# Drains in place of VectorE's waits on its own semaphore, in a kernel of state-space layer and mixture of experts

### What does this kernel compute?

```python
x = x + _L0_attn_ref(_layernorm(x), ...)   # (2, 2048, 128): a state-space layer, then GLU and projection
x = x + _L0_ffn_ref(_layernorm(x), ...)    # 14 routed experts (top 2 of 14) and 2 shared ones
...
K = jnp.exp(dtA[:, :, None] * jnp.arange(Lseq))
k = 2.0 * jnp.einsum('hn,hnl->hl', Ceff, K).real
y = irfft(rfft(u, n) * rfft(k, n))[..., :Lseq] + u * D_skip[:, None]
z = glu_W @ gelu(y) + glu_b
out = (a * sigmoid(g)) @ out_W.T + out_b + x
...
gates = softmax(xf @ router_w)
top_v, top_i = top_k(gates, 2)             # normalised, then used as weights of the experts
h = xn * rsqrt(mean(xn * xn) + RMS_EPS) * rw
expert = silu(h @ W1) @ W2
```

### Which lines change?

Every wait of VectorE on its own semaphore becomes a `drain` of VectorE, which holds the next operation until all earlier ones are done. In `chunk_step` one drain stands behind each pair of operations of the two chains, where each chain had its own waits; some operations change places (the sum of the gates `total` goes ahead, the last of the routing chain ahead of the last two of the norm). The semaphore `dve_step` goes. Waits on other engines stay, except VectorE's wait on `x2_ready`, which it counts up itself.

```diff
             def link(ins):
-                steps[0] += 1
-                ins.then_inc(dve_step, 1)
-                dve.wait_ge(dve_step, steps[0])
+                v.drain()
...
             for j in range(1, NC - 1):
-                v.tensor_tensor(m1, lr_b, sv[:, :, :, :, j - 1], ALU.mult).then_inc(dve_step, 1)
-                v.tensor_tensor(m2, li_b, sv[:, ::-1, :, :, j - 1], ALU.mult).then_inc(dve_step, 1)
-                dve.wait_ge(dve_step, steps[0] + 1)
-                steps[0] += 2
+                v.tensor_tensor(m1, lr_b, sv[:, :, :, :, j - 1], ALU.mult)
+                link(v.tensor_tensor(m2, li_b, sv[:, ::-1, :, :, j - 1], ALU.mult))
                 link(v.tensor_tensor(sv[:, :, :, :, j], sv[:, :, :, :, j], m1, ALU.add))
                 link(v.tensor_tensor(sv[:, :, :, :, j], sv[:, :, :, :, j], m2, ALU.add))
...
                 if norm:
                     dve.wait_ge(o_ps, c + 1)
                     v.tensor_tensor(x_sb[:, k], bank[4][:].rearrange("p (i d) -> p i d", i=TILES), x_sb[:, k],
                                     ALU.add).then_inc(x2_ready, 1)
+                v.drain()
                 if routes:
-                    need(a)
...
                 if routes:
-                    need(a)
-                    a = done(v.tensor_tensor(seen[:, :, 1:TILES + 1].rearrange("p e i -> p i e"), oh[:, 0], oh[:, 1], ALU.add))
+                    v.tensor_tensor(seen[:, :, 1:TILES + 1].rearrange("p e i -> p i e"), oh[:, 0], oh[:, 1], ALU.add)
                 if norm:
-                    need(b)
                     v.tensor_scalar(vars2[:, c, 1], mv[:, k, 1], LN_EPS, None, ALU.add)
-                    b = done(v.tensor_scalar(vars2[:, c, 0], mv[:, k, 1], 1.0 + RMS_EPS, RMS_EPS * LN_EPS, ALU.mult, ALU.add))
+                    v.tensor_scalar(vars2[:, c, 0], mv[:, k, 1], 1.0 + RMS_EPS, RMS_EPS * LN_EPS, ALU.mult, ALU.add)
+                v.drain()
...
                 if routes:
-                    need(a)
                     v.tensor_copy(seen[:, :, 0], upto[:, :, TILES]).then_inc(m_ready, 1)
                 if norm:
-                    need(b)
-                    b = done(v.scalar_tensor_tensor(out=tmp, in0=src, scalar=-0.703952253, in1=y0, op0=ALU.mult, op1=ALU.mult))
-                    need(b)
-                    b = done(v.tensor_tensor(tmp, tmp, y0, ALU.mult))
-                    need(b)
-                    b = done(v.scalar_tensor_tensor(out=y0, in0=tmp, scalar=1.68191391, in1=y0, op0=ALU.add, op1=ALU.mult))
+                    v.scalar_tensor_tensor(out=tmp, in0=src, scalar=-0.703952253, in1=y0, op0=ALU.mult, op1=ALU.mult)
+                    v.drain()
+                    v.tensor_tensor(tmp, tmp, y0, ALU.mult)
+                    v.drain()
+                    v.scalar_tensor_tensor(out=y0, in0=tmp, scalar=1.68191391, in1=y0, op0=ALU.add, op1=ALU.mult)
```

More of the change, by code:

```diff
@@ L232, in build_kernel @@
         pool_step = sem("pool_step")
-        dve_step = sem("dve_step")
         act_step = sem("act_step")
@@ L597, in _ @@
             v = nc.vector
-            steps = [0]
             def link(ins):
-                steps[0] += 1
-                ins.then_inc(dve_step, 1)
-                dve.wait_ge(dve_step, steps[0])
+                v.drain()
             v.memset(s_bd[:], 0.0).then_inc(sbd_zero, 1)
@@ L776, in _ @@
             after, nb, cnb, wgt = [x_[:] for x_ in e14]
[L778 to L784, removed]
             def chunk_step(c, r):
@@ L794, in chunk_step @@
                     dve.wait_ge(r_ps, r + 1)
-                    a = done(v.tensor_tensor(lg, bank[1][:, 0:TILES * E].rearrange("p (i e) -> p i e", e=E),
-                                             over_experts(roots[:, r, 1]), ALU.mult))
-                    need(a)
+                    v.tensor_tensor(lg, bank[1][:, 0:TILES * E].rearrange("p (i e) -> p i e", e=E),
+                                    over_experts(roots[:, r, 1]), ALU.mult)
+                    v.drain()
                     for i in range(TILES):
-                        last = v.max(best[:, i, :], lg[:, i, :])
-                    a = done(last)
+                        v.max(best[:, i, :], lg[:, i, :])
                 if norm:
@@ L811, in chunk_step @@
                     for i in range(TILES):
-                        last = v.max_index(which[:, i, :], best[:, i, :], lg[:, i, :])
-                    a = done(last)
+                        v.max_index(which[:, i, :], best[:, i, :], lg[:, i, :])
                 if norm:
-                    dve.wait_ge(x2_ready, c + 1)
                     for i in range(TILES * c, TILES * c + TILES):
-                        last = v.bn_stats(stats[:, i, :], x_sb[:, i, :])
-                    b = done(last)
+                        v.bn_stats(stats[:, i, :], x_sb[:, i, :])
@@ L819, in chunk_step @@
+                v.drain()
                 if routes:
-                    need(a)
                     chosen = which[:, :, 0:2].rearrange("p i k -> p k i").unsqueeze(3).broadcast_to([P, 2, TILES, E])
-                    a = done(v.tensor_tensor(oh, iota_e.unsqueeze(1).unsqueeze(1).broadcast_to([P, 2, TILES, E]), chosen,
-                                             ALU.is_equal))
+                    v.tensor_tensor(oh, iota_e.unsqueeze(1).unsqueeze(1).broadcast_to([P, 2, TILES, E]), chosen, ALU.is_equal)
@@ L824, in chunk_step @@
                 if norm:
-                    need(b)
                     for i in range(TILES * c, TILES * c + TILES):
-                        last = v.bn_aggr(mv[:, i, :], stats[:, i, :])
-                    b = done(last)
+                        v.bn_aggr(mv[:, i, :], stats[:, i, :])
+                v.drain()
                 if routes:
-                    need(a)
-                    a = done(v.tensor_tensor(seen[:, :, 1:TILES + 1].rearrange("p e i -> p i e"), oh[:, 0], oh[:, 1], ALU.add))
+                    v.tensor_tensor(seen[:, :, 1:TILES + 1].rearrange("p e i -> p i e"), oh[:, 0], oh[:, 1], ALU.add)
@@ L832, in chunk_step @@
                 if norm:
-                    need(b)
                     v.tensor_scalar(vars2[:, c, 1], mv[:, k, 1], LN_EPS, None, ALU.add)
-                    b = done(v.tensor_scalar(vars2[:, c, 0], mv[:, k, 1], 1.0 + RMS_EPS, RMS_EPS * LN_EPS, ALU.mult, ALU.add))
+                    v.tensor_scalar(vars2[:, c, 0], mv[:, k, 1], 1.0 + RMS_EPS, RMS_EPS * LN_EPS, ALU.mult, ALU.add)
+                v.drain()
                 if routes:
-                    need(a)
-                    a = done(v.tensor_tensor_scan(upto.rearrange("p e i -> p (e i)"), first.rearrange("p e i -> p (e i)"),
-                                                  seen.rearrange("p e i -> p (e i)"), 0.0, ALU.mult, ALU.add))
+                    v.tensor_tensor_scan(upto.rearrange("p e i -> p (e i)"), first.rearrange("p e i -> p (e i)"),
+                                         seen.rearrange("p e i -> p (e i)"), 0.0, ALU.mult, ALU.add)
@@ L840, in chunk_step @@
                 if norm:
-                    need(b)
-                    b = done(v.tensor_scalar(y0.bitcast(U32), src.bitcast(U32), -0.5, RSQRT_SEED, ALU.mult, ALU.add))
+                    v.tensor_scalar(y0.bitcast(U32), src.bitcast(U32), -0.5, RSQRT_SEED, ALU.mult, ALU.add)
+                v.drain()
                 if routes:
-                    need(a)
                     v.tensor_copy(seen[:, :, 0], upto[:, :, TILES]).then_inc(m_ready, 1)
                 if norm:
-                    need(b)
@@ L855, in chunk_step @@
                     slot = bank[7][:, 0:TILES * E].rearrange("p (i e) -> p i e", e=E).unsqueeze(1).broadcast_to([P, 2, TILES, E])
[L856 to L859, removed]
+                    v.tensor_tensor(sel, oh, slot, ALU.mult)
+                v.drain()
                 if routes:
-                    need(a)
                     with nc.allow_low_precision(reason="the sums are whole numbers"):
@@ L863, in chunk_step @@
                         v.tensor_reduce(pos[:, :, kr], sel, AX.X, ALU.add)
+                    dve.wait_ge(ex_ready, r + 1)
+                    v.tensor_reduce(total[:], gt, AX.X, ALU.add)
                 if norm:
-                    need(b)
-                    b = done(v.tensor_tensor(tmp, tmp, y0, ALU.mult))
+                    v.tensor_tensor(tmp, src, y0, ALU.mult)
+                v.drain()
                 if routes:
-                    dve.wait_ge(ex_ready, r + 1)
-                    a = done(v.tensor_reduce(total[:], gt, AX.X, ALU.add))
+                    v.scalar_tensor_tensor(out=gsum[:], in0=total[:], scalar=1e-9, in1=e2[:], op0=ALU.mult, op1=ALU.add)
@@ L870, in chunk_step @@
                 if norm:
-                    need(b)
-                    b = done(v.tensor_scalar(root, tmp, 0.375, -1.25, ALU.mult, ALU.add))
+                    v.tensor_tensor(tmp, tmp, y0, ALU.mult)
+                v.drain()
                 if routes:
-                    need(a)
```

(22 more changed lines are left out.)

### Where does the old version spend its time?

How to read it: one execution, slowest core, us unless ns; L and a number is a source line. 1 busy time by engine, 2 the same in 40 slices (tenths; PEclk the granted TensorE clock), 3 DMA queues, 4 the chain that set the end, 5 groups by cost and what they waited for, 6 DMA issues and landing times.

```text
span 440.5 us, 9129 instructions
## 1 busy us (share of the span) xinstructions
PE 288.1 (65%) x2806; PEld 255.0 (58%) x2806; DVE 229.8 (52%) x855; ACT 173.9 (39%) x361; POOL 174.2 (40%) x232
## 2 busy tenths in 40 slices
PE   2946647369677267875664679787888796897500
PEld 1945636258455155554554669676778686887400
DVE  7999739961376055645551674143433434434336
ACT  1574714997485235444230214323232323333200
POOL 2791000008006706445667000164646565556500
PEclk9976966759998858688658689899999989999955
DMA  7830266998001101101111011322222232222169
GB/s 172 297 151 1 70 178 177 242 313 230 0 3 36 54 6 44 34 33 39 49 36 56 6 38 51 79 70 74 67 66 76 62 88 71 70 65 73 33 254 318
DMA packets 54575, 41.66 MB, mean 95 GB/s; under 512 B 6247, under 2 KB 50940, under 8 KB 54032
## 3 DMA queue, kind: packets, MB, share of 16 engines
q1 hardware_dynamic: 47552, 29.77, 23.7%
q0 software_dynamic: 4544, 8.47, 6.0%
q10 hardware_dynamic: 2448, 3.03, 2.1%
HBM read 29.14 MB, written 13.02 MB: 96 GB/s over the span
## 4 chain that ended last, share of the span: by engine, by line
DVE 29%; PE 21%; issue 15%; another core or an unknown queue 13%; DVEq 6%; DMA 6%; SPq 6%; ACT 4%; POOLq 0%; POOL 0%; ACTq 0%
DVEq L958 5%; PE bank L1552 3%; SPq L410 2%; PE bank L1563 2%; PE bank L1303 2%; DVE u L692 2%; PE bank L1369 2%; DVE area L976 2%; DMA area<-kp_dram 2%; PE bank L1291 1%; SPq L427 1%; DVE v L959 1%; DVE stats L643 1%; DVE x_sb L995 1%
## 5 line engine op out<-in xcount | busy, mean ns | idle before, releaser
L582 POOL DMA_INDIRECT y_dram<-area,ybi x78 | 77.6, 995 | 100.1 <-DVE area L976 80.6
L576 POOL DMA_INDIRECT xs_dram<-area x64 | 62.5, 977 | 66.6 <-issue 38.7
L959 DVE COPY v<-v 128x512 f32 x84 | 36.5, 434 | 30.8 <-issue 30.8
L1552 PE MATMUL bank<-xn,v 128*128 128x128 f32 x320 | 45.0, 284 | 8.4 <-DVE v L959 5.3
L1552 PEld LDWEIGHTS bank<-xn,v 128*128 128x128 f32 x320 | 39.6, 195 | 11.9 <-issue 8.3
L1563 PE MATMUL bank<-v,xn 128*128 128x128 f32 x312 | 42.6, 280 | 6.0 <-ACT xn L1232 4.9
L1563 PEld LDWEIGHTS bank<-v,xn 128*128 128x128 f32 x312 | 38.6, 195 | 7.1 <-DVE area L976 5.6
L1232 ACT ACTIVATE xn<-bank 128x512 f32<-128x512 f32 x40 | 24.1, 602 | 38.4 <-PE bank L1552 26.9
L975 DVE COPY ybi<-area 128x2 uint32<-128x2 uint32 x39 | 7.0, 179 | 60.1 <-remote 45.9
L1227 ACT COPY xn<-bank 128x256 f32<-128x256 f32 x41 | 15.2, 372 | 39.3 <-remote 19.6
L1463 PE MATMUL bank<-v 128*128 128x128 f32 x160 | 26.5, 320 | 0.0
(11 more groups left out here) (287 smaller groups left out, 650.5 us busy)
## 6 DMA issues: line engine op xcount, KB each, us to landing
area<-kp_dram SPq DMA_DIRECT2D x12, 512.0 KB, 6.9
area<-xs_dram SPq DMA_DIRECT2D x84, 65.0 KB
x_sb<-in_L_attn_x SPq DMA_DIRECT2D x4, 512.0 KB, 8.1
area<-ab_dram SPq DMA_DIRECT2D x2, 1024.0 KB, 5.8
xn<-ab_dram SPq DMA_DIRECT2D x2, 1024.0 KB, 10.5
xn<-kp_dram SPq DMA_DIRECT2D x4, 512.0 KB, 6.8
area<-y_dram SPq DMA_DIRECT2D x4, 512.0 KB, 8.0
area<-y_dram ACTq DMA_DIRECT2D x4, 512.0 KB, 8.6
```

Source lines behind the costliest of these rows:

```text
L576: pool.indirect_dma_start(out=xs_dram.ap(), out_offset=bass.IndirectOffsetOnAxis(ap=pos[:, k, i:i + 1], axis=0), in_=hx[:, i, k, :], in_of ...
L582: pool.indirect_dma_start(out=y_dram.ap(), out_offset=bass.IndirectOffsetOnAxis(ap=ybi[:, z:z + 1].bitcast(U32), axis=0), in_=yb[:, z, :], ...
L959: v.tensor_copy(wc[:, z % STEP], v1_flat.rearrange("p (w m) -> p w m", w=2)[:, :, bass.ds(r, HID)]).then_inc(wc_ready, 1)
L1552: last = mm(bank[2 + p % 2][:, HID * j + P * c:HID * j + P * c + P], wc[:, (2 * p + j) % STEP, 1, P * c:P * c + P], xsT[:, p % 3, P * j:P ...
```

### What were the times without the change?

| | |
|---|---|
| time, median of 3 runs | 440.87 us (440.37 to 441.99) |
| profiled execution: its time, its span | 442.28 us, 440.5 us |
| VectorE busy | 229.8 us (52%), 855 instructions |
| TensorE busy | 288.1 us (65%) |
| ScalarE, GpSimd busy | 173.9 us, 174.2 us |
| chain that ended last, by engine | DVE 29%, PE 21%, issue 15%, unknown queue 13% |

### What was predicted before the run?

VectorE was taken to be on the path that sets the end in the first stage and the eight chunk steps. 440.9 + 4.6 (exposed drains) - 2.0 (idle times) = 443.5 us, range 432 to 452.

### Faster or slower?

Slower: a run takes 1.6% more time than it did.

| | before | after |
|---|---|---|
| time, median (range) | 440.64 us (435.63 to 443.08, 10 runs) | 446.25 us (443.89 to 449.46, 10 runs) |
| ratio | | 1.0156 (95%: 1.0108 to 1.0204) |
| profiled execution, span | 440.5 us | 444.7 us |
| VectorE busy | 229.8 us | 236.3 us |

The change makes the kernel slower, by 5.6 us between the medians and by 4.2 us between the two traces. The interval of the ratio stands for 4.8 to 9.0 us. The profiled execution before was slower than its median (442.28 against 440.64 us), the one after lay at it (446.45 us), so the two traces show less of the loss than the runs.

The account below looks back on a forecast made before the run.

Parts of the forecast that it names:

- A drain costs the same 0.11 us; the scan and the roots are nearly a wash: First stage: a drain costs what an own wait costs, 0.11 us, a few hundredths more or less, so almost no change.
- Even a faster scan is worth nothing, since a DMA ends last behind it: TensorE behind the scan: its third group waits for the scan, its fourth then idles 1.30 us more for a DMA.
- Six exposed drains a chunk, 4.6 us over seven chunks: Chunk steps: about six drains expose a formerly hidden pipe, 0.66 us a chunk, 4.6 us added straight onto the path.
- Idle times of 6.1 us, of which I credit a third: VectorE idle before three lines, charged to its own results: 1.5, 2.2 and 2.4 us; 2 us credited as gain.
- The way to 434 us: Strongest opposite case: drains end those idle times and their like on neighbouring lines; about 10 us go, 3 us are lost.

### Why was the prediction right in time and wrong in its reasons?

It said 443.5 us, 432 to 452 us, and rather slower than faster. It measured 446.25 us against 440.64 us. Direction and range held, and by luck: a loss of 2.6 us was forecast and 5.6 us were measured, the term that was to make the loss, the chunk steps, made none, and the one that was called a wash made nearly all of it.

**The main cause.** The loss is made in the first stage, ahead of the chunk steps, and the scan is the largest part of it. With drains everywhere but in the chunk steps the kernel took 445.48 us against 440.78 us (ratio 1.0112, 1.0063 to 1.0161); with drains in the chunk steps alone 440.68 us against 440.78 us (0.9975, 0.9937 to 1.0013). The scan's drains alone brought 4.0 us (444.48 against 440.46 us), and all drains but the scan's 3.0 us (443.50 against 440.46 us). The two make 7.0 us, more than the 5.6 us between the medians and within the interval of the whole change (4.8 to 9.0 us); the runs do not divide it more finely. Outside the first stage only 0.3 us are seen: the eight last sums of the kernel, which have drains too, took 11.03 us instead of 10.70 us.

**"A drain costs the same 0.11 us; the scan and the roots are nearly a wash": the step that failed.** An operation behind an own wait started 0.41 us after its predecessor, one that had nothing new to wait for 0.30 us after it, one behind a drain 0.45 to 0.46 us after it. A drain thus costs about 0.15 us, not 0.11; the prediction had allowed a few hundredths. The larger mistake was to count one drain for each wait at equal worth. In the scan the first sum waited for the first product only, which was two operations back, and that wait was free; the drain in its place waits for both products and costs its full 0.15 us. A step went from 1.42 us (65.55 to 66.97 before) to 1.67 us (67.17 to 68.84 after): 0.15 us for the drain in place of the free wait and 0.05 us for each of the two others. 14 steps make 3.5 us. From its first product to its last sum the scan took 23.5 us before and 27.3 us after (65.55 to 88.67 + 0.37, and 67.17 to 94.10 + 0.38; 0.43 us of it is one idle time before the last sum).

These two timelines show the step from its second product on, first with drains everywhere but in the scan, then with drains in the scan alone:

```profile
66.80 0.38 DVE L745 TENSOR_TENSOR area<-lw,st 128x128 f32<-128x128 f32 x1
67.09 0.38 DVE L748 TENSOR_TENSOR st<-st,area 128x128 f32<-128x128 f32 x1
67.51 0.39 DVE L749 TENSOR_TENSOR st<-st,area 128x128 f32<-128x128 f32 x1
```

```profile
65.69 0.37 DVE L744 TENSOR_TENSOR area<-lw,st 128x128 f32<-128x128 f32 x1
66.14 0.38 DVE L745 TENSOR_TENSOR st<-st,area 128x128 f32<-128x128 f32 x1
66.61 0.39 DVE L746 TENSOR_TENSOR st<-st,area 128x128 f32<-128x128 f32 x1
```

The first sum starts 0.29 us after the second product in the first and 0.45 us in the second.

Ahead of the scan the chains of small operations went from one in 0.22 us to one in 0.27 us. Six of them in a row, in the two kernels (groups of the timeline, before and after):

```profile
7.90 1.34 DVE L620 SCALAR_TENSOR_TENSOR q<-q,r 128x33 f32<-128x33 f32 x6
```

```profile
8.11 1.54 DVE L616 SCALAR_TENSOR_TENSOR q<-q,r 128x33 f32<-128x33 f32 x6
```

That is 0.04 us for each of them. The first statistics of the norm started 0.87 us later (12.16 and 13.03 us), and by the scan's first product the delay was 1.62 us (65.55 and 67.17 us). In the other traces the scan starts at 64.36 to 65.40 us without drains ahead of it and at 66.30 to 66.50 us with them.

**"Even a faster scan is worth nothing, since a DMA ends last behind it": right, and it says how much a slower one may cost.** TensorE's third group of products waits for the scan and its fourth for the DMA; the slack was 1.30 us in the profile before and 2.44 us in the run with drains in the chunk steps alone. The third group moved from 91.00 to 96.57 us, 5.57 us, the slack was used up, and the states of the scan were read and turned 2.6 us later (102.62 to 105.23 us). The prediction had the slack and did not use it for the case that the scan gets slower. Nor is the slack always there. The DMA is issued behind transpositions and products of TensorE, and these do not always take equally long: 16 transpositions took 2.92 us in the profile before and 2.00 us in the run with half of the scatters moved behind the chunks, whose first stage is that of before. There the DMA came early, the fourth group followed without a gap, and the states were turned at 99.09 us:

```profile
89.75 5.93 PE L1360 MATMUL bank<-area,u 128*32 128x128 f32 x128 [10.50 <-DVEq L752]
99.09 0.66 PE L1377 MATMUL bank<-ident,area 128*128 128x128 f32 x4 [0.64 <-ACT area L1125]
```

With drains in the scan alone the 16 transpositions took 1.99 us, and the states were turned at 103.03 us, 3.9 us later. So where the DMA is early the scan's drains count whole, which agrees with the 4.0 us between the runs; the profile before is of an execution with a late DMA, and hides part of them.

**"Six exposed drains a chunk, 4.6 us over seven chunks": the mechanism is there, about as large, and it came back elsewhere.** In a chunk VectorE waits for TensorE's count of the routes, multiplies by it (`sel`), and a few operations on sets `pos_ready`, which starts GpSimd's next eight scatters of rows. From `sel` to `pos_ready` it took 1.42 us before and 1.81 us after, and since this piece alternates with the scatters the period grew from about 13.9 to 14.5 us: the stretch from the third to the eighth chunk is 2.8 to 3.6 us longer in every trace with wholly drained chunk steps (67.5 to 68.2 against 64.7 us). Up to the first `pos_ready` it takes 1.1 to 1.3 us more at the same granted clock of TensorE (31.26 and 31.42 against 30.12 and 30.13 us at a clock of 1.00). But the stretch from the first to the third chunk is 3.5 to 4.7 us shorter in the same traces (28.8 to 29.0 against 32.5 to 33.5 us). Without drains `sel` of the second chunk starts while the first scatters still run (141.61 us), so two rounds of scatters run without a gap (133.96 to 154.36 us), and an activation whose product had run by 143.39 us starts only when they are over, at 155.26 us. With drained chunk steps `sel` starts only behind the first eight scatters (145.92 us with drains in the chunk steps alone, the last scatter having ended at 144.72 us); the second round starts later, and the same activation starts at 150.94 us. From the eighth chunk to the last scatter it takes 0.9 to 1.0 us less. Gains and losses cancel, and the drains of the chunk steps cost nothing in the whole.

**"Idle times of 6.1 us, of which I credit a third": wrong.** Before, 6.1 us of idle stood ahead of three small operations of the chunk steps; after, 4.1 us stand ahead of the same three, and 4.8 us ahead of the scan of the counts just before them, where 0.9 us stood. The idle times ahead of the three vanish (0.0, 0.0 and 0.3 us) when half of the scatters are moved behind the chunks, with all own waits in place. And where they are they seem to cost nothing, since behind them `sel` still waits until the scatters are over: it starts 9.01 us after the start of its chunk's gated product before and 8.85 us after (196.76 to 205.77, 199.84 to 208.69), with 1.32 and 2.87 us of idle time just ahead of it. The way to 434 us, in which drains end these idle times, falls with them.

The Trainium skill, "VectorE: DVE Perf Modes", section "The DRAIN you can't avoid", has the next operation wait until the engine's pipe is empty, though one that is not held starts earlier, and says of eight copies measured with and without semaphores that "the semaphore costs nothing extra here". This case's trace does not agree for small operations: 128x128 operations with nothing new to wait for started 0.30 us apart, with an own wait 0.41 us, with a drain 0.45 us. If every one of these waits cost as little as there, the change would have been about free; the measurement decides.

What stays open: how the loss divides exactly between the scan and the other drains (4.0 us and 3.0 us alone, 5.6 us between the medians of the whole), since no run has drains ahead of the scan and nowhere else; and why the kernel with all drains but those behind the count took 440.99 us once and 446.55 to 449.70 us three times.

### What carries over to other kernels?

Before a semaphore wait is replaced by a drain, look at which operation it waits for: here a wait for the last but one operation was free, and a drain in its place cost 0.15 us, 14 times in the scan. It would follow, though no run here tried it, that drains belong, if anywhere, behind the last of several independent operations that are all needed at once, and off the chain that another engine is waiting for. A stretch that ends in a wait for a DMA has slack only in the executions in which the DMA is late, so one trace does not give its price. And a long idle time charged to an engine's own result deserves a look at what the other engines do just then: here it went with GpSimd's scatters, and drains in place of VectorE's waits did not end it.

### What did the runs show of the hardware that was not expected?

While GpSimd issues its eight row scatters of a chunk (1.28 us apart), operations that wait for a result of TensorE, or of VectorE itself, start late towards the end of the series. With all drains TensorE's count had run by 205.96 us, and VectorE's operation that waits for it alone started at 208.69 us, 1.31 us after the last scatter. In the kernel before, VectorE's small dependent operations stood idle for about half a microsecond each. Early in a series the same wait ends at once (count run by 141.57 us, operation started at 141.61 us, six scatters in). The end of the series is not a strict bound: with drains everywhere but in the chunk steps the second chunk's operation started during the seventh scatter, 1.19 us after the count, and with all drains but those behind the count during the eighth, 1.66 us after it. With four scatters a chunk instead of eight the delay was 0.03 to 0.04 us in all eight chunks, and the period fell from 13.9 to 11.3 us. Whether the result is reported late or the start is held, and by what, is not shown; it may be anything that the scatters occupy.

A drain costs VectorE 0.04 to 0.05 us more than a wait on its own semaphore for the operation just ahead: 0.45 to 0.46 us against 0.41 us from start to start with 128x128 operations, 0.27 us against 0.22 us with 128x33.
